# Transposes of the attention numerators moved two score steps later in each unit

**Trace summary.** The page is one execution under the profiler, slowest core; times in us unless marked ns, Lnnn a source line. Parts: engine busy times, 40 slices in busy tenths (PEclk is TensorE's granted clock), DMA queues, the critical chain, the costliest instruction groups (busy, mean ns, idle before and its releaser), DMA issues.

```text
span 154.3 us, 3114 instructions; the slowest of 8 cores (151.4 to 154.3 us)
## 1 busy us (share of the span) xinstructions
PE 140.8 (91%) x1087; PEld 118.7 (77%) x1087; DVE 101.0 (65%) x345; ACT 83.9 (54%) x174; POOL 42.8 (28%) x73
## 2 busy tenths in 40 slices
PE   6978999799999999999997989899989999989971
PEld 4747999686999998999764967777686868677631
DVE  0588989955564677796544899677785949592121
ACT  3035957254517473247734386778666864647640
POOL 8341363320579602000632068030510120000000
PEclk9999999999999999999965599999999999999998
DMA  4999960000000000049049102300003000000001
GB/s 100 236 306 294 321 240 0 0 0 2 4 0 2 0 0 4 0 121 287 6 131 283 35 0 58 90 22 0 6 2 83 4 0 0 0 4 0 0 8 65
DMA packets 3395, 10.47 MB, mean 68 GB/s; under 512 B 650, under 2 KB 1276, under 8 KB 2996
## 3 DMA queue, kind: packets, MB, share of 16 engines
q1 hardware_dynamic: 3072, 10.17, 22.3%
q10 hardware_dynamic: 308, 0.10, 0.4%
HBM read 5.75 MB, written 0.26 MB: 39 GB/s over the span
## 4 chain that ended last, share of the span: by engine, by line
PE 66%; DVE 22%; DMA 4%; issue 3%; ACT 2%; POOL 1%; SPq 0%; DVEq 0%
PE banks L983 64%; DVE junk L928 6%; DMA x_tok<-x_dram 4%; DVE actT L847 2%; PE banks L1177 2%; DVE qm L945 2%; DVE xst L724 2%; DVE x_tok L832 1%; DVE zs L789 1%; DVE gt L777 1%; POOL ln L587 1%; DVE nm L939 1%; DVE stats L729 1%; DVE carry L791 1%; DVE x_tok L965 1%
## 5 line engine op out<-in xcount | busy, mean ns | idle before, releaser
L928 DVE CUSTOM_DVE_ANT_0 junk<-banks,mask 128x384 f32<-128x384 f32 x64 | 31.5, 553 | 2.0 <-PE banks L983 1.1
L514 ACT ACTIVATE sil<-banks,pack 128x384 f32<-128x384 f32 (+1 forms) x32 | 17.0, 530 | 21.9 <-PE banks L983 21.9
L983 PE MATMUL banks<-xh,W1s 128*128 128x384 f32 (+1 forms) x128 | 25.4, 320 | 1.5 <-DVE actT L847 1.4
L847 DVE SCALAR_TENSOR_TENSOR actT<-banks,pack,sil 128x384 f32<-128x384 f32 (+1 forms) x32 | 17.2, 548 | 9.2 <-ACT sil L514 8.8
L442 ACT ACTIVATE experts<-banks 128x512 f32<-128x512 f32 x32 | 18.2, 598 | 8.6 <-PE banks L983 8.4
L983 PEld LDWEIGHTS banks<-xh,W1s 128*128 128x128 f32 x128 | 19.5, 189 | 2.3 <-issue 1.7
L983 PE MATMUL banks<-experts,actT 128*128 128x128 f32 x160 | 20.5, 276 | 0.0
L983 PEld LDWEIGHTS banks<-experts,actT 128*128 128x128 f32 x160 | 19.6, 192 | 0.9 <-issue 0.2
L832 DVE SCALAR_TENSOR_TENSOR x_tok<-banks,w,x_tok 128x128 f32<-128x128 f32 x40 | 11.9, 346 | 4.9 <-PE banks L983 4.6
L591 POOL TENSOR_TENSOR W1s<-experts,W1s 128x512 fp32r<-128x512 f32 x7 | 9.1, 1302 | 19.8 <-ACT W1s L397 19.8
L983 PE MATMUL banks<-xl,W1s 128*128 128x384 f32 (+1 forms) x64 | 14.6, 309 | 0.0
(11 more groups left out here) (193 smaller groups left out, 249.5 us busy)
## 6 DMA issues: line engine op xcount, KB each, us to landing
experts<-experts_dram SPq DMA_DIRECT2D x8, 384.0 KB, 11.9
W1s<-kz SPq DMA_DIRECT2D x1, 1536.0 KB, 7.0
W1s<-W1s SPq DMA_DIRECT2D x1, 1536.0 KB, 7.1
pack<-pack_dram SPq DMA_DIRECT2D x1, 1028.0 KB, 15.1
W1s<-ks SPq DMA_DIRECT2D x8, 78.0 KB
pack<-pack_dram SPq DMA_DIRECT2D x1, 578.5 KB, 9.6
x_tok<-x_dram SPq DMA_DIRECT2D x1, 320.0 KB, 5.5
rcount<-rcount_dram SPq DMA_DIRECT2D x1, 320.0 KB, 11.6
```

The costliest lines, as they stand in the source:

```text
L514: S.activation(sil[:, u % 2, 0:n], bank[2 * (u % 2)][:, 0:n], ACT.Silu, bias=b1[:, j, e:e + 1]).then_inc(sil_ready, 1)
L847: V.scalar_tensor_tensor(out=actT[:, e % 2, j, 0:n], in0=bank[2 * (u % 2) + 1][:, 0:n], scalar=b1[:, 2 + j, e:e + 1], in1=sil[:, u % 2, 0: ...
L928: V.tensor_tensor_reduce(junk[:, 2 * (n % 2) + m, :].rearrange("p (k n) -> p k n", k=3), scores[:, :, m * P:(m + 1) * P], mask1[:, tile, : ...
L983: return pe.matmul(o, l, r_, start=first, stop=last, **k)
```

**Timings so far.**

| | us |
|---|---|
| median of 3 runs | 156.12 (155.46 to 159.03) |
| profiled execution | 156.1 |
| its span, slowest core | 154.3 (cores 151.4 to 154.3) |
| busy PE / DVE / ACT / POOL | 140.8 / 101.0 / 83.9 / 42.8 |
| chain that ended last | PE 66%, DVE 22%, DMA 4%, issue 3%, ACT 2% |

**Task.**

```python
# own block of 64 keys, and every 4th key of the whole sequence, per head
fk = jnp.concatenate([jnp.broadcast_to(k_str[:, :, None], (B, Hn, nb, ns, d)), fk_loc], axis=-2)
w = jnp.einsum('bhnqd,bhnkd->bhnqk', fq, fk) * scale + fmask
w = jax.nn.softmax(w, axis=-1)
o1 = jnp.einsum('bhnqk,bhnkd->bhnqd', w, fv)
...
x = x + attn(layernorm(x)) + fourier_layer(layernorm(x))
```

**Change tried.** T of the unit before, which stood between the fourth and the fifth of a unit's six score steps, stands after the fifth and after the first A step of the unit after next. The order of all other steps is the same. Since all engines walk the list, the order changes on TensorE (transposes) and on VectorE (normalisation and row maxima).

```diff
         steps += [("N", u + 1, 0), ("M", u + 1, 0)] * more
-        steps += [("S", u, 3)]
+        steps += [("S", u, 3), ("S", u, 4)]
+        if u + 2 < UNITS:
+            steps += [("A", u + 2, 0)]
         steps += [("T", u - 1, 0)] * (u > 0)
-        steps += [("S", u, 4)]
+        steps += [("S", u, 5)]
         if u + 2 < UNITS:
-            steps += [("A", u + 2, 0), ("S", u, 5), ("A", u + 2, 1)]
-        else:
-            steps += [("S", u, 5)]
+            steps += [("A", u + 2, 1)]
         steps += ends[u:u + 1]
```

**Forecast.** TensorE was taken to bound the attention units; losses of 0.95 us in units 1, 3 and 4 and 0.65 us in unit 2, less 0.04 us in each unit, gave about +3.3 us and 159.3 us, range 157.9 to 160.5.

**Outcome.** The edit cost 1.7% of the run time.

The changed kernel took 159.47 us (median of 4 runs, 158.38 to 159.66) against 156.93 us before (155.46 to 159.03): a ratio of 1.0169, 95% interval 1.0114 to 1.0223, or some 2.65 us. The profiled execution took 158.38 us.

A forecast was written before the change was run, and what follows sets the result against it.

The forecast's parts named there:

- The wait stays, and almost nothing is gained: Ahead of the transposes, 0.29 us: the score product put there waits for its exponential's bank and starts some 0.04 us sooner.
- The loss per unit: Attention units with a late piece or residual's product: 0.9 to 1.0 us in units 1, 3, 4; about 0.65 in unit 2.
- The start of the piece: Projection piece behind the transposes on TensorE, in their bank: starts near 121.55 instead of 120.62, after the later normalisation.
- Units 5 and 6 I count as nil: Last attention units, which have no projection piece in the bank of the transposes: no loss counted from the later normalisation.
- TensorE has no slack further on to take it up: TensorE behind the delayed pieces: nothing absorbs the delay, so the sum of about +3.3 us reaches the kernel's time.
- it bounds the units: Attention units: TensorE sets the pace, nearly always busy, with a unit lasting 7.2 us.

**Why the prediction was right.**

The prediction was 159.3 us, slower by some 3.3 us, because a projection piece would wait for a bank that VectorE frees late. The kernel took 159.47 us, about 2.65 us slower. The cause is the one named; its size was put about a quarter too high. That 159.3 and 159.47 lie so close is partly luck: the forecast was counted from 156.12 us, and with a fourth run the kernel before came to 156.93. The outcome held for likeliest, slower by over 2% with a chance of 0.55, is left open: the ratio is 1.0169, with an interval that ends at 1.0223.

Times below are counted in each attention unit from the moment at which VectorE starts to read the bias product; a max-score product is a step A on TensorE, whose row maxima VectorE reads.

- **The main cause.** The transposes, and the next projection piece (or the residual's product), use the same PSUM bank, so the piece waits until VectorE has normalised the transposes. In the changed order VectorE first reads two passes of row maxima, 0.96 us. The piece then starts at 2.86 us instead of 1.99, and TensorE stands idle 0.71 us ahead of it in four units, 2.8 us in all. Units 1 to 5 together grew from 35.93 to 38.62 us, and only the four with a piece grew. With VectorE alone put in the changed order, TensorE's order kept, the piece started at 3.08 us, the same units grew by 3.94 us, and the kernel took 163.79 us against 159.42 of the kernel before beside it.
- **"The wait stays, and almost nothing is gained"**, said of the 0.29 us ahead of the transposes, was right. In unit 3 the score product put in their place waits 0.23 us for its exponential and starts at 0.48 us, where the transposes had started at 0.53. With the transposes one score step later but ahead of the row maxima, that same wait stood in every unit and the units took 35.97 us. The exponential's new share of the chain of waits is a change of name.
- **The loss per unit**, forecast as 0.95 us in units 1, 3 and 4 and 0.65 us in unit 2, was too much: they lost 0.86, 0.79, 0.73 and 0.31 us. This term, 3.5 us in the forecast, measured 2.69 us. The start of the piece was forecast well, 0.93 us later against 0.87 measured. What was mis-sized is how much of that delay is charged. In unit 2 the max-score product behind the short piece had a wait of its own, 0.36 us for VectorE's row maxima, and the piece's delay ran inside it: the two started 0.80 us apart before and 0.39 after, so 0.41 us of the delay cost nothing. The forecast had seen this wait and allowed too little for it. In unit 3 the long piece had filled that wait almost wholly already (0.81 us before, 0.79 after), so nearly all was charged there: the next max-score product came 0.85 us later, and the one behind it 0.78 us later (4.69 against 3.91). What gave back these 0.07 us is not shown.
- **"Units 5 and 6 I count as nil"** held for unit 5: 7.19 us before and after. It has no piece, so the next max-score product could start 0.24 us sooner (2.56 against 2.80 us), but the one behind it came only 0.11 us sooner (3.80 against 3.91 us), since VectorE now normalises between the two readings, and the gain was gone at the unit's end.
- **"TensorE has no slack further on to take it up"** was right from unit to unit: the 2.69 us lost in the units are the 2.65 us of the result. Right behind the piece there was slack, the 0.41 us of unit 2. There and in unit 5, where TensorE waited 0.64 us, VectorE's row maxima set the pace before, and not TensorE, of which the forecast said that it bounds the units.
- **Neither half of the move is costly alone.** Behind the score step alone the units took 35.97 us; behind the max-score step alone, with both ahead of the score step so that VectorE could begin earlier, 35.03 us and a time 0.5% below the kernel before, within the spread of those runs. The cost comes from both together: maxima that are read late (from 1.38 us on, against 0.63 in that last kernel), and the normalisation behind them.
- **A larger dose** bore this out. With the transposes behind both max-score products the piece waited 1.65 us, and where the clock stayed full the five units took 42.22 us, 6.29 us above the kernel before. On the slowest core the granted clock also fell in all four units with a piece, which cost another 6.2 us; the kernel took 171.68 us.

Not tried was a bank of its own for the piece, since all eight are in use in these units.

**What to carry to other kernels.**

When one list of steps orders several engines, moving a step on the engine that is short also moves its reader on another engine; work out when that reader ends, and who waits for the buffer it frees. A removed wait gains only up to the next condition of the step put in its place: 0.29 us became 0.23. Where a delayed step ran beside another wait, charge only what outlasts it, and take equal times of units with unequal work as the sign of such a wait.

**What the runs showed of the hardware.**

With the transposes behind both max-score steps, TensorE waited 1.65 us once per unit. In 21 of the 32 units 1 to 4 of the eight cores, a granted clock of 0.50 followed, on core 2 after the engine had been busy for all of the 1.51 us between wait and fall; in the other 11 the clock stayed at 1.00 behind the same wait. A unit with a fall took 1.5 to 1.6 us longer than the same unit without (10.05 against 8.48, 10.47 against 8.93, 10.40 against 8.86). Waits of 0.71 and 0.93 us in the same place left the clock at 1.00 in all units 1 to 5 of every core. The Trainium skill, "TensorE: Matmul & The Clock Gate", Part 1, "What's actually happening", says that the clock has two states, 1.2 and 2.4 GHz; the stretches at 0.50 and 1.00 agree.
